# Transposed one-hots from broadcast keys on VectorE, and orders that reach two groups ahead, in a two-layer graph network kernel

### Which function is being tuned?

```python
h = relu(layernorm(x))
x = x + L0(h, W, b, edge_weight, src, dst)      # h @ W.T + b, gathered by src, weighted, summed by dst
h = relu(layernorm(x))
msg_input = concat([h[src], h[dst]], axis=1)
for t in range(4):
    m = relu(msg_input @ W1[t] + b1[t]) @ W2[t] + b2[t]
    msgs += where(edge_type == t, m, 0)
agg = segment_sum(msgs, dst)
gi = agg @ W_ih.T + b_ih;  gh = h @ W_hh.T + b_hh
r, z = sigmoid(i_r + h_r), sigmoid(i_z + h_z)
n = tanh(i_n + r * h_n)
x = x + (1 - z) * n + z * h
```

### What does the change do?

Keys of all edges are also written as bf16 to a table in HBM. In layer 1, SyncE loads the keys of eight tiles at a time, broadcast to all 128 partitions, and VectorE compares them with the partition number: that is the transposed one-hot. TensorE's transposes and ScalarE's copies of layer 1 are gone. The two buffers of the key rows take the place of two of the twelve gather slots. VectorE accumulates a group one step later, ScalarE's relu stands one step earlier in its order, and the steps of a chunk are spread from 1 to 11 groups after its start, where they stood 0 to 5 after; `h1b` and `hotT` get a third buffer.

```diff
-        R0, R1 = 6, 12
+        R0, R1 = 6, 10
...
+            eng.scalar_tensor_tensor(key16.rearrange("p (g e) -> p g e", g=NBLK), cap_a, float(T), typ_a,
+                                     ALU.mult, ALU.add).then_inc(s["key16_in"], 1)
...
-        STEPS1 = NGRP + 6
+        STEPS1 = NGRP + 12
+        U_AGG, U_AGGC, U_GATE, U_RZ, U_PRE, U_TANH, U_NEW, U_OUT, U_ADD, U_ST = 1, 1, 3, 3, 5, 5, 7, 8, 9, 11
...
+            def keys_of(o):                                   # SyncE
+                if o >= 2:
+                    eng.wait_ge(s["hot1"], 2 * o - 2)
+                row = key_tab[o * TO * P:(o + 1) * TO * P].rearrange("(a e) -> a e", a=1)
+                eng.dma_start(key_rows[o % 2], row.to_broadcast([P, TO * P])).then_inc(s_k[o % 2], 16)
...
             def hots(g):                                      # VectorE
                 if g >= NG:
                     eng.wait_ge(s["out1"], g - NG + 1)
-                eng.tensor_tensor(hot[:, g % NG], mid(iota_p, GT), bcast(key_t[:, g * GT:(g + 1) * GT], KEYS),
+                eng.tensor_tensor(hot[:, g % NG], mid(iota_p, GT), bcast(key_t[:, g * GT:(g + 1) * GT], KEYS), ALU.is_equal)
+                o, half = divmod(g, 2)
+                eng.wait_ge(s_k[o % 2], 16 * (o // 2 + 1))
+                if g >= HT:
+                    eng.wait_ge(s["exp1"], g - HT + 1)
+                eng.tensor_scalar(hotT[:, g % HT, :], key_rows[o % 2][:, half * GT * P:(half + 1) * GT * P], part[:, :], None,
                                   ALU.is_equal).then_inc(s["hot1"], 1)
...
+            def add_up(g):
+                if g == 0:
+                    eng.wait_ge(s["zeroed"], 3)
+                    eng.wait_ge(s["c_pe"], NPAIR)
+                if g % NG == 0:
+                    base[:] = bases(eng, g * GP, NG * GP)
+                eng.wait_ge(s["out1"], g + 1)
+                for p in range(GP):
+                    if g or p:
+                        eng.wait_ge(s["acc1"], g * GP + p)
+                    a = accs[:, bass.ds(base[g % NG * GP + p] * T, KEYS)]
+                    eng.tensor_tensor(a, pb[4 + g % 2][:, p * KEYS:(p + 1) * KEYS], a, ALU.add).then_inc(s["acc1"], 1)
+
+            base = []
             for g in range(-3, STEPS1):
+                if 0 <= g + 1 < NGRP:
+                    total(g + 1)
                 if g + 3 < NGRP:
                     hots(g + 3)
-                if 0 <= g + 1 < NGRP:
-                    total(g + 1)
-                if (c := chunk_at(g, 4)) is not None:
+                if 0 <= g - 1 < NGRP:
+                    add_up(g - 1)
+                if (c := chunk_at(g, U_ADD)) is not None:
                     add_x(c)
-                if (c := chunk_at(g, 2)) is not None:
+                if (c := chunk_at(g, U_PRE)) is not None:
                     candidate(c)
-                if (c := chunk_at(g, 3)) is not None:
+                if (c := chunk_at(g, U_NEW)) is not None:
                     blend(c)
-                if 0 <= g < NGRP:
-                    if g == 0:
-                        eng.wait_ge(s["zeroed"], 3)
-                        eng.wait_ge(s["c_pe"], NPAIR)
-                    if g % NG == 0:
-                        base = bases(eng, g * GP, NG * GP)
-                    eng.wait_ge(s["out1"], g + 1)
...
-            for g in range(-2, STEPS1):                       # ScalarE
-                if g + 2 < NGRP:
-                    hot_copy(g + 2)
-                if 0 <= g < NGRP:
-                    relu(g)
+            for g in range(-1, STEPS1):
+                if g + 1 < NGRP:
+                    relu(g + 1)
...
-            for g in range(-3, STEPS1):                       # TensorE
-                if g + 3 < NGRP:
-                    turn(g + 3)
-                if 0 <= g + 2 < NGRP:
+            for g in range(-2, STEPS1):
+                if g + 2 < NGRP:
                     expand(g + 2)
                 if 0 <= g < NGRP:
                     sums(g)
```

More of the change, by code:

```diff
@@ L70, in gnn_program @@
     c_tab = nc.dram_tensor("c_tab", [NCH * T, CW], F32).ap()
+    key_tab = nc.dram_tensor("key_tab", [NT * P], BF16).ap()
     base_tab = nc.dram_tensor("base_tab", [PB * (NBLK + 1)], I32).ap()
@@ L95, in gnn_program @@
         w_a, src_a, typ_a, rel_a, key_a, src4_a, cap_a = (tmp(n) for n in range(3, 10))
+        HT = 3
         edge0 = sb("edge0", [P, 3 * NT])
@@ L134, in gnn_program @@
         hot = sb("hot", [P, NG, GT, KEYS])
-        hotT = sb("hotT", [P, 2, GT * P])
+        hotT = sb("hotT", [P, HT, GT * P])
         bg_raw = hotT[0:6, 0, 0:D]
@@ L150, in gnn_program @@
         st = sb("st", [P, 3, T * D])
-        h1b = sb("h1b", [P, 2, CW])
+        h1b = sb("h1b", [P, 3, CW])
         h1s = h1b[:, 0, :]
@@ L196, in ones_of @@
             return accs[:, k * TO * CW:(k + 1) * TO * CW].rearrange("p (t n) -> p t n", n=CW)
+        K16 = A0 + 10 * ECOL
+        key16 = accs[0:PB, K16:K16 + ECOL // 2].bitcast(BF16)
+        key_rows = [a[:, :, :, :].rearrange("p a b n -> p (a b n)").bitcast(BF16) for a in (nodew, nodehot)]
         stats2 = sb("stats2", [P, 2, 6])
         rs2 = sb("rs2", [P, 2])
-        h1_pair = h1b[:, :, :].rearrange("p a n -> p (a n)")
+        h1_pair = h1b[:, 0:2, :].rearrange("p a n -> p (a n)")
         cnt_pair = cntb[0:T, :, :].rearrange("p a n -> p (a n)")
@@ L214, in slot1 @@
                 return edge0[:, (k - NG) * GT * D:(k - NG + 1) * GT * D].rearrange("p (t d) -> p t d", d=D)
[L215 to L218, removed]
+            return g_more[:, k - 2 * NG]
         stf = st[:, :, :].rearrange("p a b -> p (a b)")
@@ L232, in gnn_program @@
             "step scan flagsum oct rows_out masks prep baseout basein "
-            "rel_go pstep floats rel_in keys_in preT preC wrap x_again "
+            "rel_go pstep floats rel_in keys_in key16_in key_st preT preC wrap x_again "
             "stats0 sqrt0 norm0_a norm0_d norm0_p zeroed xs_pad tab tab_t tab_c tab_m tab_e "
@@ L252, in gnn_program @@
         s_g1 = [sem(f"s_gather1_{q}") for q in range(R1)]
-        s_ld = [sem(f"s_ld{q}") for q in range(2)]
+        s_k = [sem(f"s_keys{q}") for q in range(2)]
+        s_ld = [sem(f"s_ld{q}") for q in range(3)]
         s_q = [sem(f"s_qwin{q}") for q in range(NG)]
@@ L821, in l0_act @@
             eng.wait_ge(s["preT"], 6)
+            eng.wait_ge(s["key_st"], 16)
             eng.activation(accs[:, A0:], nought[:, :].to_broadcast([P, NPAD * T - A0]), ACT.Copy).then_inc(s["zeroed"], 1)
@@ L1295, in p_out @@
                 eng.wait_ge(s["st_p"], p * 32 + 16)
+                if p == 0:
+                    eng.wait_ge(s["key_st"], 16)
                 part_c = accs[:, Z0 + p * ZW:min(Z0 + (p + 1) * ZW, NPAD * T)]
@@ L1366, in f0_sp @@
                 eng.dma_start(c_rows[:, 2 * p:2 * p + 2, :], cntb[0:T, :, :]).then_inc(s["st_c"], 16)
-                eng.dma_start(h_rows[:, 2 * p:2 * p + 2, :], h1b[:, :, :]).then_inc(s["st_h"], 16)
+                eng.dma_start(h_rows[:, 2 * p:2 * p + 2, :], h1b[:, 0:2, :]).then_inc(s["st_h"], 16)
                 eng.wait_ge(s["c_pe"], p + 1)
@@ L1400, in windows @@
                     eng.dma_start(qwin[:, g % NG, p, :], q_rows[bass.ds(b * T, KEYS), :]).then_inc(s_q[g % NG], 16)
+            def keys_of(o):
[3 more added lines that the diff above has]
+                eng.dma_start(key_rows[o % 2], row.to_broadcast([P, TO * P])).then_inc(s_k[o % 2], 16)
+            eng.wait_ge(s["key_st"], 16)
+            eng.wait_ge(s["acc0"], NOCT)
+            keys_of(0)
+            keys_of(1)
             def node_rows(c):
+                if c >= 3:
+                    eng.wait_ge(s["u_new"], c - 2)
                 if c >= 2:
-                    eng.wait_ge(s["u_new"], c - 1)
-                eng.dma_start(h1b[:, c % 2, :], h_tab[c * P:(c + 1) * P, :]).then_inc(s_ld[c % 2], 16)
-                eng.dma_start(cntb[0:T, c % 2, :], c_tab[c * T:(c + 1) * T, :]).then_inc(s_ld[c % 2], 16)
+                    eng.wait_ge(s["u_agg"], c - 1)
+                eng.dma_start(h1b[:, c % 3, :], h_tab[c * P:(c + 1) * P, :]).then_inc(s_ld[c % 3], 16)
+                eng.dma_start(cntb[0:T, c % 2, :], c_tab[c * T:(c + 1) * T, :]).then_inc(s_ld[c % 3], 16)
             def finished(c):
@@ L1416, in f1_sp @@
                     windows(g + 2, base)
+                if g >= 0 and g % 2 == 1 and (g + 1) // 2 + 1 < NOCT:
+                    keys_of((g + 1) // 2 + 1)
                 if (c := chunk_at(g, -2)) is not None:
                     node_rows(c)
-                if (c := chunk_at(g, 5)) is not None:
+                if (c := chunk_at(g, U_ST)) is not None:
                     finished(c)
@@ L1453, in blend @@
                 eng.wait_ge(s["u_tanh"], c + 1)
-                seq(eng, eng.tensor_tensor(d, h1b[:, c % 2, :], n_, ALU.subtract))
+                seq(eng, eng.tensor_tensor(d, h1b[:, c % 3, :], n_, ALU.subtract))
                 seq(eng, eng.tensor_tensor(d, d, z, ALU.mult))
@@ L1460, in add_x @@
```

(50 more changed lines are left out.)

### Where does the old version spend its time?

How to read it: one execution, slowest core, us unless ns; L and a number is a source line. 1 busy time by engine, 2 the same in 40 slices (tenths; PEclk the granted TensorE clock), 3 DMA queues, 4 the chain that set the end, 5 groups by cost and what they waited for, 6 DMA issues and landing times.

```text
span 2732.9 us, 24938 instructions
## 1 busy us (share of the span) xinstructions
PE 1323.5 (48%) x7484; PEld 1144.8 (42%) x7484; DVE 767.1 (28%) x2024; ACT 625.1 (23%) x1662; POOL 1592.6 (58%) x1697
## 2 busy tenths in 40 slices
PE   3223334333433343434146655655665666666556
PEld 3223222222222222322045555655655556555556
DVE  6112222222222222222023333333333333333333
ACT  4212222222222222224011212121212212122122
POOL 2766666666666666663655555555556565555550
PEclk9555666666666666667577888888889888888888
DMA  8112222222222222222222222222222222222220
GB/s 189 52 45 55 71 72 71 71 72 71 72 71 72 71 72 71 73 71 85 58 60 62 60 66 62 69 57 68 57 70 68 63 68 59 67 64 69 68 60 24
DMA packets 159906, 186.42 MB, mean 68 GB/s; under 512 B 49761, under 2 KB 118204, under 8 KB 159395
## 3 DMA queue, kind: packets, MB, share of 16 engines
q0 software_dynamic: 53248, 109.16, 15.4%
q1 hardware_dynamic: 105278, 74.84, 9.8%
q10 hardware_dynamic: 1244, 0.79, 0.1%
HBM read 149.29 MB, written 35.35 MB: 68 GB/s over the span
## 4 chain that ended last, share of the span: by engine, by line
another core or an unknown queue 31%; PE 20%; POOL 17%; issue 16%; DVE 6%; ACT 5%; SPq 2%; DMA 1%; DVEq 1%; ACTq 0%
POOL accs L1186 17%; PE bank L1560 6%; PE bank L1550 6%; PE bank L1541 4%; ACT accs L1277 3%; DVE hot L1432 2%; DVE accs L1485 2%; DVE rows L1440 1%; SPq L328 1%; ACT hotT L1494 1%; PE bank L1573 1%; PE bank L1583 1%; PE bank L1328 1%; PE bank L1347 1%
## 5 line engine op out<-in xcount | busy, mean ns | idle before, releaser
L1186 POOL DMA_INDIRECT accs<-h_tab,src_t x832 | 787.1, 946 | 424.8 <-issue 243.6
L1328 PE MATMUL bank<-accs 128*125 128x132 f32 x1664 | 313.6, 329 | 456.3 <-issue 455.2
L1328 PEld LDWEIGHTS bank<-accs 128*125 128x125 f32 x1664 | 280.5, 237 | 499.8 <-issue 491.9
L1541 PE MATMUL bank<-ident,hot 128*128 128x128 f32 x832 | 166.8, 334 | 592.7 <-DVE hot L1432 389.1
L1386 POOL DMA_INDIRECT G<-p_tab,src_t x288 | 272.6, 946 | 245.3 <-DVE rows L1440 115.9
L1485 DVE TENSOR_TENSOR accs<-bank,accs 128x128 f32 x416 | 121.3, 292 | 928.5 <-remote 422.9
L1541 PEld LDWEIGHTS bank<-ident,hot 128*128 128x128 f32 x832 | 107.8, 166 | 632.2 <-DVE hot L1432 422.9
L1386 POOL DMA_INDIRECT edge<-p_tab,src_t x272 | 257.2, 946 | 190.3 <-DVE rows L1440 108.6
L1550 PE MATMUL bank<-qwin,hotT 128*128 128x128 f32 x1664 | 288.5, 331 | 0.9 <-ACT hotT L1494 0.9
L1277 ACT ACTIVATE accs<-accs,edge 128x128 f32<-128x128 f32 x832 | 251.6, 390 | 111.8 <-DMA accs<-h_tab,src_t 92.7
L1560 PE MATMUL bank<-hot,rows 128*128 128x128 f32 x1664 | 276.2, 321 | 1.2 <-ACT rows L1498 1.2
(11 more groups left out here) (161 smaller groups left out, 1409.0 us busy)
## 6 DMA issues: line engine op xcount, KB each, us to landing
qwin<-q_tab SPq DMA_DIRECT2D x416, 64.0 KB
accs<-h_tab,src_t POOLq DMA_INDIRECT x832
p_tab<-st SPq DMA_DIRECT2D x25, 250.0 KB
p_tab<-hot SPq DMA_DIRECT2D x25, 250.0 KB
q_tab<-st SPq DMA_DIRECT2D x25, 250.0 KB
q_tab<-hot SPq DMA_DIRECT2D x25, 250.0 KB
G<-p_tab,src_t POOLq DMA_INDIRECT x288
edge<-p_tab,src_t POOLq DMA_INDIRECT x272
```

The source lines that it names most:

```text
L1186: eng.indirect_dma_start(slot0(o % R0)[:, t, 0:D], None, h0_tab, bass.IndirectOffsetOnAxis(src_t[:, k:k + 1], 0)).then_inc(s_g0[o % R0], 16)
L1328: ins = eng.matmul(pb[SUM_BANK[o % 4]][0:CW, 0:FW], ones_of(o % HR)[:, t, :], slot0(o % R0)[:, t, :], start=t == 0, stop=t == TO - 1)
L1541: ins = eng.transpose(pb[0][:, t * P:(t + 1) * P], hot[:, g % NG, t, :], ident[:, :])
```

### How long did it take before?

| What | Value |
|---|---|
| Median of the runs | 2726.17 us |
| The profiled execution | 2735.02 us, span 2732.9 us |
| PE / PEld busy | 1323.5 / 1144.8 us (48% / 42%) |
| VectorE busy | 767.1 us (28%) |
| ScalarE busy | 625.1 us (23%) |
| GpSimd busy | 1592.6 us (58%) |
| DMA | 186.42 MB, mean 68 GB/s |

### What happened to the run time?

Faster: a run takes 5.0% less time than it did.

The kernel after takes 2588.65 us (median of ten runs, 2586.32 to 2591.28), where the kernel before took 2724.04 us (ten runs, 2707.54 to 2741.24). The ratio is 0.9503, with a 95% interval of 0.9474 to 0.9532. The profiled execution has a span of 2584.6 us.

The account below looks back on a forecast made before the run. GpSimd's gathers were taken to bound layer 1: 20 us per four groups plus one idle of about 3.5 us, 5.9 us a group, 145 us less over 208 groups, 2580 us; weighed with a faster case to 2555 us, range 2450 to 2650.

Parts of the forecast that it names:

- second step in flight: Layer 1: after the change two steps overlap, VectorE with about 3.2 us of work a group, TensorE 3.3 to 5.5.
- second reading: Layer 1: the stall is a latency two steps in flight hide; 5.1 to 5.4 us a group, 2440 to 2480 us; weighed less.
- single idle: GpSimd in layer 1: one idle of about 3.5 us per four groups: 1.7 until release, 0.7 accumulate, 0.7 total, 0.3 issue.
- smaller idles: GpSimd's shorter idles in layer 1, behind its gathers, claimed to go; 5.9 us a group, 0.7 less.
- the stall: VectorE in layer 1: stands 7 us before the accumulation at each fourth group, where it also reads eight addresses.
- reading of the wait as a register read: VectorE's 7 us wait at each fourth group: an address read that comes through only once GpSimd falls silent; not isolated.
- removed work: Layer 1, a group: four transposes of 0.33 us off TensorE and a 0.60 us copy off ScalarE.
- way to slower: Layer 1: key rows and the SBUF-only compare hold up gathers or windows; 6.8 us a group, 2770 us; slower overall 0.06.

### Why was the prediction right, and where its reason was not?

**The main cause.** The new orders of the work make most of the gain. With them alone, TensorE's transposes and ScalarE's copies kept, the ratio to the kernel before was 0.963 (0.9592 to 0.9669), 101 of the 135 us that the time fell, from 2724.04 to 2588.65 us (ratio 0.9503, 0.9474 to 0.9532). With the new compare alone it was 0.9844 (0.9803 to 0.9885), 42 us. In the trace the gain shows as less waiting of GpSimd. It issues as many gathers at the same 0.95 us in both kernels, but its waits for VectorE's total, which gives it its next order, fell from 255.1 to 195.3 us in the 1000 us from 1500, from 1.71 to 1.19 us a group, and the pace went from 6.7 to 6.1 us a group. Idles of GpSimd of more than 1 us fell from 88 to 60 and did not get shorter (3.0 and 3.3 us on average). That a second step in flight is what spares them is argued from this and not shown: the run with the new orders moved the accumulation, the total, the relu and the steps of a chunk together.

**The size of the gain: close, in part by luck.** The prediction said: 5.0 us of gathers a group stay, plus an idle once in four groups, 5.9 us a group and 0.7 less than before, 2580 us. It then went down to 2555 us, with a range of 2450 to 2650, to give weight to a second reading. Measured were 6.1 us and 0.6 less. The single idle was put at 3.5 us; it was 3.3 us on average (3.57 in the timeline shown), but came about every three groups (runs of eleven gathers on average, worked out from the trace), not every four. That is most of the difference between 5.9 and 6.1. The step that the smaller idles go is borne out: 40 of the 88 idles over 1 us were under 2.5 us before, and 5 of the 60 after. But the form of the sum, GpSimd's work plus a fixed idle, is not how the time is made up. With 0.70 us a group more of work for GpSimd the ratio was still 0.9487, and the idle shrank by about as much.

**The second reading did not come.** It was that two steps in flight hide the stall as a latency, at 5.1 to 5.4 us a group and 2440 to 2480 us. By the prediction's own working, 1.2 to 1.5 us less over 208 groups, the times would be about 2410 to 2480 us. The pace was 6.1 us.

**The reading of the wait as a register read was wrong.** The prediction took VectorE's wait of 7 us, once in four groups, for a read of addresses that comes through when GpSimd falls silent. The trace of the kernel before settles it; these are the reads from 1500 to 2500 us (times, then ns as least/median/most):

```profile
L716 DVEq TENSOR_LOAD <-base_row x37: 593/596/603, 1520.2 to 2482.8; - x37
```

Each read took 0.6 us. In the kernel after it takes as long, and in 40 of 41 cases VectorE's next step, which works out an address from what was read, came 0.12 us behind it, with gathers going on too. There VectorE waits 8 to 10 us before the total, which reads no address, and ScalarE, which reads none at all, waits with it: 12.22 us, ended 0.28 us ahead of VectorE's. Both wait for work of TensorE that by its records had ended 7 to 10 us earlier. The other half of the reading, that the gathers are what holds them, is borne out by what follows.

**The gathers set the pace, by their number.** With two of the four gathers of a group left out, the kernel after took 2059.9 us and 3.4 us a group. With the same two left out and GpSimd kept busy by memsets, it took 2314.27 us: 4.8 us a group, GpSimd's own work, with VectorE waiting for data to land and GpSimd for nobody. With all gathers but a quarter of their bytes it took 2590.77 us (ratio 0.9485), the same as without the edit. So neither the bytes nor a busy GpSimd holds the other engines to 6.1 us, but four gathers a group. Whether it is their issue by GpSimd or the handling of their packets by the DMA queue was not parted: every run that had fewer of the one had fewer of the other.

The Trainium skill, Perfetto Trace Analysis, section "DMA Instruction — SWDGE (GPSIMD)", says that the profiler's interval of such an instruction ends with the descriptors and not with the data. The trace agrees: the record is 0.946 to 0.949 us with 512 and with 128 bytes a row.

**What the hold looks like.** SyncE's register moves, which wait for nobody, have a median of 0.03 us. In the kernel after 56 of 326 took 0.6 us or more, most of them about 0.70 us: 54 of the 184 between the fourth and the eleventh gather of a row, and 1 of the 72 before the fourth. With half the gathers and memsets in their place none of 292 did. So during long rows of gathers SyncE goes slowly even where it needs no other engine; the signals of TensorE are not all that is held.

**Where the rest of the gain went.** With half the gathers the change is worth 2368.57 less 2059.9, 309 us, since a group takes 4.85 us in the old kernel and 3.4 in the new. With all gathers it is worth 135 us. More than half of what the change could give is lost to the gathers.

**The work taken from TensorE and ScalarE counts for less than the orders.** The prediction had named the removed work and the two steps side by side and had not said which one pays. The orders alone gave 101 us and the compare alone 42, so that the compare on top of the orders is worth about 34. Where the compare's gain lies is open: from 1500 to 2500 us the kernel with it alone ran at 6.67 us a group, like the kernel before, but on a chip where the kernel before is 32 us slower. Both kernels with half of the change have ten gather slots where the kernel before has twelve; what the two slots are worth was not tested.

**The way to slower did not come.** It was that the compare which reads and writes only SBUF, and 256 KB of keys for two groups, hold up gathers or windows. The compare took 0.48 us where the other takes 0.68, and a gather took 0.948 us against 0.946 before, a start every 1.25 us in both. The Trainium skill, SBUF — State Buffer, section "SBUF: two separate sides", warns that VectorE, in a mode with two ports, locks GpSimd out of writing descriptors. If this compare does so, it costs no time that these records show. That it uses such a mode no run here shows.

**What stays open.** Why four gathers a group cost the others 6.1 us. A pause of 0.70 us a group between gathers left the time at a ratio of 0.9487, and pauses of 0.07 us at each gather at 0.9462: GpSimd's idle shrank by about as much as was added, so that the time beyond its 5.0 us stayed at 1.0 to 1.2 us a group. Against the need of a silence of 2.5 to 3 us speaks the run with a pause once a group: it had 18 silences of more than 1.5 us in 114 groups where the kernel after has 60 idles in 164; with the pauses at each gather 35 remained. One silence of about 1 us a group may still be what counts. Whether the sum of the time without gathers counts, or each gather slows the other engines by a share of its own, is not settled. Nor is it shown when TensorE's work truly ends in these waits, since the ends of its matmuls are modelled.

### What carries over to other kernels?

When several engines that wait for different things resume together shortly after another engine stops, suspect that engine, even if it is busy only 60% of the time, and test it: take away a part of its instructions, then put other work in their place. Here two gathers fewer gave 3.4 us a group instead of 6.1, and memsets in their place 4.8. Look at instructions that wait for nobody, such as SyncE's register moves, before you put a wait down to a particular read or signal. A new order of the work, in which steps overlap more, pays even under such a hold, but only a part of what it gives without it (135 of 309 us here, for the change as a whole). To tell what each part of a change is worth, run each part alone and compare ratios on the same chip: here the parts gave 101 and 42 us of 135, and the pace read off traces from different chips would have given the compare nothing.

### What did the runs show of the hardware?

- Waits of VectorE over 3.5 us in layer 1 of the kernel after ended 2.5 us (median) after the end of GpSimd's last indirect gather. With half of the gathers none of them was left.
- During rows of gathers, 56 of 326 register moves of SyncE took 0.6 us or more where the median is 0.03 us; with memsets in place of half the gathers, none of 292.
- Two gathers fewer a group made a group 2.7 us shorter (6.1 to 3.4 us), where GpSimd's own issue of the two is 2.5 us. Memsets of GpSimd in their place cost only their own time.
- A memset of 128x80 floats by GpSimd took 0.17 to 0.20 us, and hid in the 0.30 us between two gathers but for 0.07 us.
- A read of addresses into VectorE's registers took 0.6 us in both kernels.
- The granted clock in layer 1 was 0.83 before, 0.73 after and 0.96 with half the gathers. In the kernel after eight expansions took 2.07 us at 2005 us, where the granted clock was 0.50 (1.2 GHz), and 1.06 us at 2012.8 us, at the full 2.4 GHz. What the lower clock cost it was not measured.
